# Making a gate by features in 512-column matmuls, with a transposing DMA, beside attention on eight cores

## The diff under test

The gate's product swaps its operands: the weight block of 128 features is stationary, and 512 tokens move, so a gate fill is 33 matmuls of 512 columns and not 132 of 128. The result has features on partitions, so its bias is one number to a partition (`c_bb`, loaded once, in place of the broadcast rows `bbrow`). VectorE writes the gate to one buffer, `yfeat`, and a transposing DMA, issued from SyncE, turns it by tokens into `ych`; the unit's end waits for that DMA (`s_yt`), and the next gate's product waits until `yfeat` is read. SyncE's program becomes a loop over steps that also holds the stores and the loads of the input. The first eight guard norms' product and maximum come four steps later. The last head's fills are spread over 10, 14, 14 and 14 steps in place of 12 of every 16.

```diff
-NMM = {"K": 32, "Q": 32, "G": 132}
-COST = {"K": 4, "Q": 4, "G": 1}
+NMM = {"K": 32, "Q": 32, "G": 33}
+COST = {"K": 1, "Q": 1, "G": 1}
...
-                spread([f0 + b], list(range(base + 16 * b, base + 16 * b + 12)))
+                spread([f0 + b], list(range(base + (0, 10, 24, 38)[b], base + (10, 24, 38, 52)[b])))
...
-def at_step(fills, later):
+def at_step(fills, later, first=0):
     out = {}
     for i, f in enumerate(fills):
-        out.setdefault(DONE[f] + later, []).append(i)
+        out.setdefault(DONE[f] + later + (first if DONE[f] < PRO else 0), []).append(i)
...
-ROPE_PT, ROPE_NM, ROPE_MX = at_step(ROPES, 6), at_step(ROPES, 8), at_step(ROPES, 9)
+ROPE_PT, ROPE_NM, ROPE_MX = at_step(ROPES, 6), at_step(ROPES, 8, 4), at_step(ROPES, 9, 4)
...
+            for st in range(LAST):
+                n = st - PRO
+                for g in GATE_Y.get(st, ()):
+
+                    e.wait_ge(s_y, g + 1)
+                    if g >= 1:
+                        e.wait_ge(s_yt, 16 * g)
+                    if g >= 4:
+                        e.wait_ge(s_avf, g - 3)
+                    e.dma_start_transpose(out=ych[g % 4].rearrange("p (t c) -> p t c", c=128), in_=yfeat).then_inc(s_yt, 16)
+                if n % 16 == 1 and 1 < n <= 64 * NH + 1:
+                    u = n // 16 - 1
+                    e.wait_ge(s_res, u + 1)
+                    e.dma_start(out=out[u], in_=xo[u % 2]).then_inc(s_out[u % 2], 16)
+                    if u + 2 < 64:
+                        e.wait_ge(s_out[u % 2], 16 * (u // 2 + 1))
+                        e.dma_start(out=xo[u % 2], in_=xr[u + 2]).then_inc(s_xl[u % 2], 16)
...
-                e.wait_ge(s_y, GATE_OF[(h, b)] + 1)
+                e.wait_ge(s_yt, 16 * (GATE_OF[(h, b)] + 1))
...
-                e.tensor_tensor(ubuf.rearrange("p (t c) -> p t c", c=128),
-                                bank[5 + f % 2][:].rearrange("p (t c) -> p t c", c=128),
-                                bbrow[h % 2].unsqueeze(1).to_broadcast([128, 4, 128]), ALU.add).then_inc(s_fev[f % 2], 1)
+                e.tensor_scalar(ubuf, bank[5 + f % 2][:], c_bb[:, h:h + 1], None, ALU.add).then_inc(s_fev[f % 2], 1)
...
                 e.wait_ge(s_t, g + 1)
-                e.scalar_tensor_tensor(out=ych[g % 4], in0=tbuf, scalar=1.0, in1=ubuf,
+                if g >= 1:
+                    e.wait_ge(s_yt, 16 * g)
+                e.scalar_tensor_tensor(out=yfeat, in0=tbuf, scalar=1.0, in1=ubuf,
                                        op0=ALU.add, op1=ALU.mult).then_inc(s_y, 1)
...
-                        t, fc = 4 * b + j // 33, j % 33
                         if f == GATES[0] and j == 32:
                             e.wait_ge(s_hwT, 2)
-                        mm = e.matmul(ps[:, 128 * (j // 33):128 * (j // 33) + 128],
-                                      tile_of(t)[:, fc, :] if fc < 32 else hwT[:, 128 * t:128 * t + 128],
-                                      wt[:, 128 * fc:128 * fc + 128], start=fc == 0, stop=fc == 32)
+                        mm = e.matmul(ps[:], wt[:, 128 * j:128 * j + 128],
+                                      xn4[:, b, j, :] if j < 32 else hwT[:, 512 * b:512 * b + 512],
+                                      start=j == 0, stop=j == 32)
```

More of the change, by code:

```diff
@@ L118, in build_nc @@
     bk2 = nc.dram_tensor("bk2", [128, NKV], F32, kind="ExternalInput").ap()
-    bbr = nc.dram_tensor("bbr", [NH, 128], F32, kind="ExternalInput").ap()
+    bb2 = nc.dram_tensor("bb2", [128, NH], F32, kind="ExternalInput").ap()
     bvr = nc.dram_tensor("bvr", [1, 512], F32, kind="ExternalInput").ap()
@@ L137, in build_nc @@
         c_bk = SB("c_bk", [128, NKV], F32)
+        c_bb = SB("c_bb", [128, NH], F32)
         c_br = SB("c_br", [128, 8], F32)
@@ L167, in build_nc @@
         qraw, qsw = b16(30208, 512), b16(31232, 512)
[L168 to L173, removed]
+        exps = [b16(32256 + 1024 * i, 512) for i in range(4)]
+        ych = [b16(36352 + 1024 * i, 512) for i in range(4)]
+        turned, wide, wideT = b16(44544, 512), f32(45568, 32), f32(45696, 32)
+        ubuf, tbuf, prod = f32(40448, 512), f32(42496, 512), f32(44544, 512)
+        xo = [f32(46592, 512), f32(48640, 512)]
+        yfeat = b16(50688, 512)
         hwT = b16(51712, 2048)
@@ L197, in build_nc @@
         s_out = [sem("s_out0"), sem("s_out1")]
-        s_bb = [sem("s_bb0"), sem("s_bb1")]
+        s_yt = sem("s_yt")
         s_tr, s_v, s_lg, s_fill, s_s, s_av = sem("s_tr"), sem("s_v"), sem("s_lg"), sem("s_fill"), sem("s_s"), sem("s_av")
@@ L261, in _ @@
             e.dma_start(out=c_bk[:], in_=bk2).then_inc(s_cst, 16)
+            e.dma_start(out=c_bb[:], in_=bb2).then_inc(s_cst, 16)
             e.dma_start(out=c_br[:], in_=brr.partition_broadcast(128)).then_inc(s_cst, 16)
@@ L265, in _ @@
             e.wait_ge(s_vadd, NT)
-            for h in range(2):
-                e.dma_start(out=bbrow[h], in_=bbr[h:h + 1, :].partition_broadcast(128)).then_inc(s_bb[h], 16)
             for u in range(2):
                 e.dma_start(out=xo[u], in_=xr[u]).then_inc(s_xl[u], 16)
[L270 to L278, removed]
+            for st in range(LAST):
[14 more added lines that the diff above has]
+                        e.dma_start(out=xo[u % 2], in_=xr[u + 2]).then_inc(s_xl[u % 2], 16)
             e.wait_ge(s_out[0], 16 * 32)
@@ L290, in vadd @@
                 if t == 0:
-                    e.wait_ge(s_cst, 64)
+                    e.wait_ge(s_cst, 80)
                 e.tensor_tensor(vt4[:, t, :, 0:128], bank[4 + t % 4][:].rearrange("p (k c) -> p k c", c=128),
@@ L441, in gate_u @@
                 e.wait_ge(s_fill, f + 1)
-                e.wait_ge(s_bb[h % 2], 16 * (h // 2 + 1))
                 if g >= 1:
                     e.wait_ge(s_y, g)
-                e.tensor_tensor(ubuf.rearrange("p (t c) -> p t c", c=128),
-                                bank[5 + f % 2][:].rearrange("p (t c) -> p t c", c=128),
-                                bbrow[h % 2].unsqueeze(1).to_broadcast([128, 4, 128]), ALU.add).then_inc(s_fev[f % 2], 1)
+                e.tensor_scalar(ubuf, bank[5 + f % 2][:], c_bb[:, h:h + 1], None, ALU.add).then_inc(s_fev[f % 2], 1)
             def gate_y(g):
                 e.wait_ge(s_t, g + 1)
-                e.scalar_tensor_tensor(out=ych[g % 4], in0=tbuf, scalar=1.0, in1=ubuf,
+                if g >= 1:
+                    e.wait_ge(s_yt, 16 * g)
+                e.scalar_tensor_tensor(out=yfeat, in0=tbuf, scalar=1.0, in1=ubuf,
                                        op0=ALU.add, op1=ALU.mult).then_inc(s_y, 1)
@@ L724 @@
         m["bvr"] = np.ascontiguousarray(bv[p * 512:p * 512 + 512].reshape(1, 512))
-        m["bbr"] = np.ascontiguousarray(bb[p * 2048:p * 2048 + 2048].reshape(NH, 128))
+        m["bb2"] = np.ascontiguousarray(bb[p * 2048:p * 2048 + 2048].reshape(NH, 128).T)
         halves.append(m)
```

## What the kernel has to compute

```python
xn = _layernorm(x, axis=-1)
s = attn(xn, wq, bq, wk, bk, wv, bv)        # rope; softmax(q k / sqrt(128)) v
base_out = xn @ W_base.T + b_base
weights = sparsemax(xn @ W_router.T + b_router)
h = einsum('bsd,edr->bser', xn, lora_A)
expert_out = einsum('bser,bse,ero->bso', h, weights, lora_B)
x = x + s * silu(base_out + expert_out)
```

## Where the time went without the edit

| what | value |
|---|---|
| time, median of 3 runs | 1741.01 us (1734.77 to 1758.53) |
| the profiled execution's own time | 1751.65 us |
| span of its slowest core (all cores) | 1750.1 us (1727.3 to 1750.1 us) |
| TensorE matmul (PE) busy | 1674.5 us, 96% |
| TensorE weight load (PEld) busy | 1199.4 us, 69% |
| VectorE (DVE) busy | 687.2 us, 39% |
| ScalarE (ACT) busy | 894.9 us, 51% |
| chain that ended last | PE 92%, DVE 2%, DMA 2%, issue 2%, ACT 1% |

### One profiled run, no edit

One profiled execution on the slowest core, in us unless ns is written; L12 is line 12 of the kernel. 1 busy time (PEld: TensorE's weight loads), 2 busy tenths in 40 slices (PEclk: granted clock), 3 DMA queues, 4 the chain that ended last, 5 costly groups with the idle time before them and its releaser, 6 DMA issues.

```text
span 1750.1 us, 46962 instructions; the slowest of 8 cores (1727.3 to 1750.1 us)
## 1 busy us (share of the span) xinstructions
PE 1674.5 (96%) x17770; PEld 1199.4 (69%) x18048; DVE 687.2 (39%) x1836; ACT 894.9 (51%) x1333; POOL 87.2 (5%) x193
## 2 busy tenths in 40 slices
PE   2799998999999999999999999999999999999998
PEld 2645583768568686767586868585676767777777
DVE  3667327333352424242543333333524242424242
ACT  2233202454455656554556565644556565656566
POOL 1000000000000000000000000000000000000000
PEclk8878889999999999999999999999999999999999
DMA  9675141122232222221222222223222222222200
GB/s 145 115 124 106 30 88 26 39 50 47 48 65 52 50 53 52 56 52 39 50 53 50 52 51 52 50 52 62 53 51 52 51 53 51 52 50 52 51 32 32
DMA packets 30313, 100.04 MB, mean 57 GB/s; under 512 B 3984, under 2 KB 6032, under 8 KB 22800
## 3 DMA queue, kind: packets, MB, share of 16 engines
q0 software_dynamic: 8784, 62.13, 20.9%
q1 hardware_dynamic: 21312, 34.89, 6.2%
HBM read 142.36 MB, written 16.78 MB: 91 GB/s over the span
## 4 chain that ended last, share of the span: by engine, by line
PE 92%; DVE 2%; DMA 2%; issue 2%; ACT 1%; DVEq 1%; ACTq 0%; POOLq 0%
PE pb L612 30%; PE pb L608 28%; PE pb L624 13%; PE pb L640 10%; PE pb L550 7%; DMA ar<-xb 2%; PE pb L586 2%; PE pb L541 2%; DVE ar L299 1%; ACT ar L498 0%; DVE ar L307 0%; DVE part L411 0%; DVE ar L408 0%; ACT xnt L486 0%; DVEq L409 0%
## 5 line engine op out<-in xcount | busy, mean ns | idle before, releaser
L498 ACT ACTIVATE ar<-pb,cneg 128x512 bf16<-128x512 f32 x1024 | 701.9, 687 | 603.7 <-PE pb L640 536.2
L612 PE MATMUL pb<-xnt,ar 128*128 128x512 bf16 x2522 | 633.1, 379 | 4.5
L608 PE MATMUL pb<-ar,xnt 128*128 128x128 bf16 x8192 | 551.0, 219 | 9.0 <-issue 0.2
L608 PEld LDWEIGHTS pb<-ar,xnt 128*128 128x128 bf16 x8192 | 505.7, 98 | 56.8
L612 PEld LDWEIGHTS pb<-xnt,ar 128*128 128x128 bf16 x2560 | 249.5, 98 | 245.2 <-issue 2.3
L624 PE MATMUL pb<-vt,ar 128*128 128x129 bf16 x4096 | 379.0, 220 | 2.1 <-ACT ar L498 1.6
L624 PEld LDWEIGHTS pb<-vt,ar 128*128 128x128 bf16 x4096 | 283.9, 98 | 105.5 <-issue 2.5
L640 PE MATMUL pb<-ar 128*128 128x512 bf16 x784 | 297.1, 379 | 0.0
L550 PE MATMUL pb<-ar,xnt 128*128 128x512 bf16 (+1 forms) x800 | 132.8, 333 | 5.4 <-ACT xnt L486 5.4
L408 DVE STREAM_TRANSPOSE ar<-ar 128x512 bf16<-128x512 bf16 x80 | 56.9, 711 | 159.9 <-ACT ar L520 159.5
L550 PEld LDWEIGHTS pb<-ar,xnt 128*128 128x128 bf16 x800 | 67.4, 105 | 64.9 <-issue 58.5
(11 more groups left out here) (68 smaller groups left out, 749.5 us busy)
## 6 DMA issues: line engine op xcount, KB each, us to landing
ar<-wblk POOLq DMA_DIRECT2D x36, 1056.0 KB, 9.3
ar<-xb POOLq DMA_DIRECT2D x16, 1024.0 KB, 9.9
ar<-xr SPq DMA_DIRECT2D x64, 256.0 KB, 2.6
out<-ar SPq DMA_DIRECT2D x64, 256.0 KB, 2.8
ar<-wvp POOLq DMA_DIRECT2D x4, 1024.0 KB, 21.5
ar<-law POOLq DMA_DIRECT2D x1, 1088.0 KB, 15.6
ar<-bbr SPq DMA_DIRECT2D x16, 64.0 KB, 7.7
ar<-cosf POOLq DMA_DIRECT2D x1, 512.0 KB, 14.6
```

Source lines behind the costliest of these rows:

```text
L498: e.activation(exps[n % 4], bank[n % 3][:], AF.Exp, bias=cneg[:, u % 8:u % 8 + 1], scale=RSC).then_inc(s_exp, 1)
L608: mm = e.matmul(ps[:, 128 * (j // 33):128 * (j // 33) + 128], tile_of(t)[:, fc, :] if fc < 32 else hwT[:, 128 * t:128 * t + 128], wt[:, 12 ...
L612: mm = e.matmul(ps[:], wt[:, 128 * j:128 * j + 128], xn4[:, b, j, :], start=j == 0, stop=j == 31)
```

## A guess before measuring

The prediction took TensorE to bound the kernel from the first head on. Savings of 20 us for the gate, 5 for the norms and 1 for the last head took 1741 us to 1715 us, range 1697 to 1745.

## On the chip

New time over old: 0.9857, so faster.

The changed kernel takes 1715.16 us (median of 4 runs, 1714.01 to 1715.66); its ratio to the kernel before is 0.9857, with a 95% interval of 0.9823 to 0.9891, so it is 1.4% faster. The profiled execution took 1715.66 us; its cores span 1703.5 to 1713.7 us.

The account below looks back on a forecast made before the run.

Parts of the forecast that it names:

- The gate's term: Attention heads: gate in 512 columns runs at the query's pace, 0.039 us less for about 32 steps of 16 heads, 20 us.
- The norms' term: Before the first head: four later steps cover TensorE's 7.0 us of waits for VectorE's quarter sums; 5 us saved.
- The last head: Last attention head: its gate fills are spread better, about 1 us saved.
- The turn: Gate's transposing transfer of 128 KB: 3 to 6 us, with 6 to 7 us free, so nothing on the path.
- The feared case: Rival: transfer takes 12 us, each head's first ending 5 us late, about 1795 us; slower by over 2% 0.12.

## Review

### Why the prediction was right, and which terms were mis-sized

The prediction summed three gains on TensorE, 20 us for the gate, 5 for the norms and 1 for the last head, with nothing lost to the turning transfer, to 1715 us. The kernel took 1715.16 us. The mechanisms held; the sizes were 15.2, 6.4 and 1.8 us, 23.4 in all. The stages show no more than that. The remaining 2.5 us of the 25.9 between the two medians (1741.01 and 1715.16) are not traced to the change: the time ahead of the first fill alone differs by up to 22 us between the cores of one execution. That the total came out to 0.2 us is luck: one term was too large, two were too small, and 2.5 us came from elsewhere.

**The main cause: fewer weight loads for the same columns.** TensorE sets the pace of the heads (busy for 10.00 of 10 us in the windows of the changed kernel, granted clock 1.00), and each pair of weight load and matmul cost about 2.5 ns beside its columns. A gate fill went from 132 pairs to 33. With all else of the change kept and the gate put back to 128 columns, a usual head took 85.5 us in place of 84.5, as it did before, and the stretch from the first unit's end to the last 1403.3 us in place of 1388.1; with 256 columns 1393.2 us, a third of the way, as a cost per pair asks. These rows are of the addition that ends a unit, with its first and last start, in the changed kernel and then with the gate put back to 128 columns:

```profile
L382 DVE TENSOR_TENSOR ar<-ar x64: 691/692/694, 322.6 to 1710.7; 128x512 f32<-128x512 f32 x64
```

```profile
L382 DVE TENSOR_TENSOR ar<-ar x64: 691/692/695, 322.3 to 1725.6; 128x512 f32<-128x512 f32 x64
```

With 128 columns the fills between the two additions have 6138 pairs more (99 in each of about 62 fills): 15.2 us / 6138 = 2.5 ns. The Trainium skill, "TensorE: Matmul & The Clock Gate", section "Back-to-back issue gap", gives the isolated gap at the full clock as the columns over 2.4 GHz plus 2.5 ns; the 2.5 ns here agrees. The same section of the Trainium skill says that a stream of weight loads and matmuls departs from this formula, with about 81 ns a matmul at 128 columns and 131 ns at 512. The stream here doesn't: four matmuls of 128 columns cost only about 7.5 ns more than one of 512.

**The gate's term was too large by about 30%.** It came from 1.325 us for a step with gate products against 1.286 us for one with query products, 0.039 us for each of 32 steps, 1.25 us a head. The measured head gained 1.0 us, 0.03 us a step. In the kernel before, 16 steps of a usual head took 21.6 us with gate products and 21.1 to 21.2 us with query products, by the starts of the score product that runs once a step: 1.35 and 1.32 us a step, 0.03 apart. The prediction had counted its step times from weight loads in windows of 10 us, where one load more or less in 140 moves the query step by 0.009 us, a quarter of the difference that was wanted. The spacing of one line that runs once a unit gives a head to 0.1 us in 85:

```profile
L372 DVE TENSOR_TENSOR ar<-ar x64: 691/692/694, 341.9 to 1747.0; 128x512 f32<-128x512 f32 x64
```

This row of the kernel before (first and last start of the addition that ends a unit) held 1405.1 us for 63 units, without counting.

**The norms' term was a little small.** Before the first head TensorE waited 7.0 us in all for VectorE's quarter sums, which the guard norms are made from; the change lets TensorE's product on them come four steps later. The prediction was that four steps, about 3.4 us, cover waits of at most 2.0 us each, and that VectorE, busy for 8.22 of 10 us, might take something back: 5 us saved. VectorE took next to nothing back: with the old steps alone put back the prologue took 64.1 to 64.4 us, with the later ones 57.8 to 58.0 us, at the same VectorE work (45 us), and the wait fell from 7.0 to 0.8 us. TensorE had waited in order for a result that it needed only for a side product; once later, the next fills ran meanwhile.

**The last head.** It has no queries to make for a next head, so its gate fills are spread by themselves, and the change spreads them wider. About 1 us was expected of it; the part of the 17.0 us that isn't the gate's is 1.8 us. With the gate back in 128 columns but the new spread kept, the last head took 59.3 us, against 60.9 with the old spread.

**The turn was off the path, as predicted, but not everywhere by the margin claimed.** The turn is the transposing transfer of the gate. The prediction saw 6 to 7 us free between the making of each head's first gate block and its use at the unit's end, and put the transfer at 3 to 6 us. In a usual head of the changed kernel VectorE's gate product and the unit's end lie so (start, duration in us, and in brackets the idle time and its releaser):

```profile
1044.47 0.69 DVE L460 SCALAR_TENSOR_TENSOR ar<-ar 128x512 bf16<-128x512 f32 x1 [2.78 <-ACT ar L524]
1052.49 0.24 DVE L371 RECIPROCAL rz<-pb 128x2 f32<-128x2 f32 x2 [7.33 <-PE pb L632]
```

From the product's end at 1045.16 to 1052.49 there are 7.3 us for a transfer of 2.7 us. In the last head, whose steps are shorter and whose fills are spread wider, they are closer (the second row is the issue of the turn):

```profile
1664.12 0.69 DVE L460 SCALAR_TENSOR_TENSOR ar<-ar 128x512 bf16<-128x512 f32 x1 [3.01 <-ACT ar L524]
...
1664.98 1.18 SPq L281 DMA_TRANSPOSE ar<-ar  x1
...
1667.86 0.24 DVE L371 RECIPROCAL rz<-pb 128x2 f32<-128x2 f32 x2 [3.06 <-PE pb L632]
```

Here 3.05 us are left. This turn landed 2.4 us after its issue, about 0.5 us before the unit's end, so a transfer at the upper end of the 3 to 6 us, which the prediction took to cost nothing, would have lengthened the last head by about 3 us (an estimate from these rows). Two runs show how close it was. With the gate in 256 columns this one turn took 3.3 to 4.0 us on three of the eight cores, and the last head grew by 0.4 to 1.1 us there. With every transfer made twice, the usual heads stayed at 84.5 us and the last one took 2.7 us more on the slowest core, most of it at its first unit. The feared case, a transfer of 12 us, didn't come: the 64 turns landed within 2.4 to 4.5 us on the slowest core, and within 6.3 us on the others.

**The profiles' own difference is not the change's.** The slowest cores of the two profiled executions differ by 36.4 us. 17.0 lie in the heads, 6.7 in the prologue and 12.5 ahead of the first fill, where the change adds one small load (8 KB) and leaves out two (64 KB each). In that stage the router's and experts' first product ran like this on the slowest core of before, and then on that of the changed kernel (the stretch from its first matmul to the first fill):

```profile
216.40:252.40 36.00, 35.91 (x514) 35.85 (x514) 6.17 (x32) 0.00 (x0) 2.11 (x4) 0.81 0.59 109
```

```profile
209.60:239.90 30.30, 30.30 (x513) 30.27 (x512) 6.13 (x31) 0.00 (x0) 2.12 (x4) 1.00 0.68 126
```

The same matmuls took 36.0 us at a mean granted clock of 0.81 and 30.3 us at 1.00. That is 5.7 of the 12.5 us. Four of the eight cores of before had the longer stretch (35.7 to 36.0 us), the other four the shorter one; in the changed kernel all eight had 30.3 to 30.5 us. No run shows why, so it is left out of the account of the change.

### What to carry to other kernels

Where TensorE runs without gaps, count pairs of weight load and matmul, not only columns: here each pair cost about 2.5 ns beside its columns, which is 2.5 in some 56 ns at 128 columns (an estimate: 128 columns at 2.4 GHz and the 2.5 ns), and the wider form pays if the turn of its result can be hidden behind the units' own slack. Measure stages from one line that runs once in each of them, core by core, and leave out stages whose clock differs. Before a transfer is put between a product and its use, look for the tightest place, often the last round where the filler work has run out.

### What the runs showed of the hardware that was not expected

A transposing transfer of 128 KB within SBUF landed in 2.7 us (the median), as long as a plain load of 256 KB, though packets under 512 B went from 3,984 to 38,688 in the profile. Its issue held SyncE's queue for 1.18 us, against 0.34 us of a plain one.

In the prologue of before, waits were followed on some cores by a lower granted clock. Windows of core 0:

```profile
260.00:265.00 5.00, 2.90 (x14) 1.14 (x13) 4.07 (x15) 1.32 (x2) 0.53 (x1) 0.95 0.27 30
265.00:270.00 5.00, 5.00 (x18) 1.93 (x17) 4.05 (x17) 0.63 (x1) 0.00 (x0) 0.71 0.92 188
```

TensorE was busy for 2.90 of 5 us, and then the granted clock averaged 0.71 for 5 us, so part of it at the lower level of 1.2 GHz. Yet the prologue took 64.3 us on this core and 64.4 us on core 1, where the clock stayed at 1.00: TensorE waited less for the quarter sums where it ran slower, 4.7 against 6.5 us. That was not so everywhere: on cores 3, 4 and 5, at a mean of 0.95 to 0.97, the prologue took 65.5 to 65.8 us. What makes the clock fall was not shown; TensorE was also fully busy in the stretch of the router's product at 0.81.
